# Scale rows of gate and up 1 to 3 and of down seeded into every fourth partition and copied on within SBUF, last down chunk in column halves

**Trace summary.** One profiled execution on the slowest core, in us unless ns is written; L12 is line 12 of the kernel. 1 busy time (PEld: TensorE's weight loads), 2 busy tenths in 40 slices (PEclk: granted clock), 3 DMA queues, 4 the chain that ended last, 5 costly groups with the idle time before them and its releaser, 6 DMA issues.

```text
span 166.8 us, 1747 instructions; the slowest of 8 cores (163.8 to 166.8 us)
## 1 busy us (share of the span) xinstructions
PE 160.4 (96%) x539; PEld 101.6 (61%) x539; DVE 97.5 (58%) x175; ACT 63.5 (38%) x146; POOL 37.6 (23%) x48
## 2 busy tenths in 40 slices
PE   6969999999999999999999999999999999999992
PEld 6824446466667677686778768784555566544440
DVE  1000771475893999771969846378494747859301
ACT  3100016131757957737198986215611011101100
POOL 2000000000332573915326397820000000000000
PEclk9998888888888888888888888888888888888888
DMA  5999999999999999999998089993999991000001
GB/s 108 254 293 340 343 314 357 345 352 342 325 312 308 289 229 351 387 288 293 271 337 297 30 252 262 325 384 100 262 294 257 307 370 57 0 0 0 0 0 63
DMA packets 13273, 40.43 MB, mean 242 GB/s; under 512 B 1296, under 2 KB 6032, under 8 KB 13008
## 3 DMA queue, kind: packets, MB, share of 16 engines
q1 hardware_dynamic: 13120, 40.20, 76.4%
q10 hardware_dynamic: 144, 0.13, 0.2%
HBM read 40.06 MB, written 0.26 MB: 242 GB/s over the span
## 4 chain that ended last, share of the span: by engine, by line
PE 86%; DMA 6%; ACT 4%; issue 1%; SPq 1%; DVE 0%; DVEq 0%; ACTq 0%
PE ps L872 47%; PE ps L934 7%; DMA raw<-in_wk 6%; PE ps L898 6%; PE ps L885 6%; PE ps L892 6%; PE ps L997 5%; PE ps L979 4%; PE ps L922 3%; ACT probs L474 2%; PE ps L1101 1%; ACT w_hi L444 1%; PE ps L1011 1%; ACT zs L513 1%; SPq L369 1%
## 5 line engine op out<-in xcount | busy, mean ns | idle before, releaser
L872 PE MATMUL ps<-raw,xT 128*128 128x448 f32 x64 | 32.7, 634 | 0.0
L410 POOL TENSOR_SCALAR probs<-probs,recip 128x128 f32<-128x128 f32 x32 | 15.2, 492 | 62.7 <-DVE recip L732 62.7
L444 ACT CAST w_hi<-raw 128x1024 fp32r<-128x1024 f32 x22 | 22.2, 1046 | 0.1
L872 PE MATMUL ps<-raw,xnT 128*128 128x512 f32 x40 | 22.2, 699 | 0.0
L398 POOL TENSOR_TENSOR w_lo<-raw,w_hi 128x1024 fp32r<-128x1024 f32 x8 | 19.1, 2390 | 8.3 <-ACT w_hi L444 8.1
L624 DVE TENSOR_TENSOR w_lo<-raw,w_hi 128x1024 fp32r<-128x1024 f32 x14 | 17.1, 1223 | 6.2 <-ACT w_hi L444 6.2
L872 PEld LDWEIGHTS ps<-raw,xT 128*128 128x128 f32 x64 | 14.0, 222 | 10.2 <-issue 8.0
L872 PE MATMUL ps<-raw,cT 128*128 128x512 f32 x32 | 16.6, 679 | 1.7 <-DMA raw<-in_wk 1.7
L647 DVE TENSOR_TENSOR raw<-raw,ps 128x448 f32<-128x448 int32 x20 | 12.1, 618 | 5.7 <-PE ps L922 5.7
L872 PE MATMUL ps<-raw,hT 128*128 128x512 f32 x28 | 15.4, 699 | 0.0
L898 PE MATMUL ps<-w_hi,o_hi 128*128 128x512 f32 x32 | 14.5, 540 | 0.0
(11 more groups left out here) (103 smaller groups left out, 214.1 us busy)
## 6 DMA issues: line engine op xcount, KB each, us to landing
raw<-in_wq SPq DMA_DIRECT2D x16, 512.0 KB, 16.7
raw<-in_wo SPq DMA_DIRECT2D x16, 512.0 KB, 18.8
raw<-in_gate_w SPq DMA_DIRECT2D x8, 448.0 KB, 12.2
raw<-in_up_w SPq DMA_DIRECT2D x8, 448.0 KB, 11.7
scale_d<-in_scales SPq DMA_DIRECT2D x2, 1792.0 KB, 14.2
raw<-in_down_w SPq DMA_DIRECT2D x6, 512.0 KB, 9.4
raw<-in_wk SPq DMA_DIRECT2D x4, 512.0 KB, 8.9
raw<-in_wv SPq DMA_DIRECT2D x4, 512.0 KB, 12.3
```

Source lines behind the costliest of these rows:

```text
L410: nc.gpsimd.tensor_scalar(probs[:, g % 2, h, :], probs[:, g % 2, h, :], recip[:, g % 2, h:h + 1], 1.0, ALU.mult, ALU.mult).then_inc(s_norm, 1)
L444: nc.scalar.copy(split_of(w_hi, p), raw_of(p)).then_inc(s_hi, 1)
L872: last = nc.tensor.matmul(out, left[WHOLE][:, p.first + i, :], raw_of(p)[:, i, :], start=(start and i == 0), stop=(stop and i == p.blocks ...
```

**Starting point.**

- time of the kernel before, median of 2 runs: 167.61 us (167.03 to 168.19)
- the profiled execution's own time: 168.69 us
- its span, slowest core (all cores: 163.8 to 166.8): 166.8 us
- mean granted clock of TensorE: 0.826 of full speed
- TensorE busy: 160.4 us (96%)
- VectorE, ScalarE, GpSimd busy: 97.5, 63.5, 37.6 us
- chain that ended last, share of TensorE: 86%
- moved by DMA: 40.43 MB, of it 40.06 MB read from HBM
- issue to landing, median: `scale_early`, `scale_middle`, `scale_d`: 21.9, 6.5, 14.2 us

**Reference program.**

```python
x = x + cross_attention(layernorm(x), ctx, ctx, mask)     # 32 query heads, 8 KV heads, d_k 128
def dequantize(w, scales, zeros):                         # one row of scales per 128 rows of w
    return (w - repeat(zeros, 128)) * repeat(scales, 128)
h = layernorm(x)                                          # per core: 128 x 512, float32
gate = silu(h @ dequantize(gate_w, gate_s, gate_z))       # gate_w int32 512 x 1792, gate_s 4 x 1792
up = h @ dequantize(up_w, up_s, up_z)
x = x + (gate * up) @ dequantize(down_w, down_s, down_z)  # down_w int32 1792 x 512, down_s 14 x 512
```

**Change tried.** The three spread chunks up 2, gate 3 and up 3 get copies in SBUF like the others, so six chunks are copied and two are spread. A copy is no longer read from HBM for all 128 partitions: a seed DMA fills every fourth partition, the queue waits for it, and three DMAs copy it within SBUF to the other partitions. The scales of down are loaded in the same way from an array of their own. The rows for spreading shrink to 32, loaded once and not twice, the zero rows are loaded once and not three times, and ScalarE casts them to `zs` in two steps instead of one. In the last down chunk, the left and the right half of the columns are summed one after the other in banks of their own, and the residual is added to the earlier chunks' sum ahead of that.

```diff
-SCALE_ROWS = 48
-SCALE_LO = 64
+SCALE_ROWS = 32
+SCALE_LO = SCALE_ROWS
 SCALE_PARTS = SCALE_LO + SCALE_ROWS
...
-COPIED_CHUNKS = [CHUNK["gate", 1], CHUNK["up", 1], CHUNK["gate", 2]]
-EARLY_COPIES, MIDDLE_COPIES = 2, 1
+COPIED_CHUNKS = [CHUNK[kind, j] for j in range(1, FC) for kind in ("gate", "up")]
+EARLY_COPIES, MIDDLE_COPIES = 2, 4
+
+SEED = 4
...
-        scale_hl = sb(top, "scale_hl", [SCALE_PARTS, DM], F32R)
+        scale_hl = sb(top, "scale_hl", [SCALE_PARTS, FW], F32R)
...
-                    sp.dma_start(zero_rows[at:at + ZERO_ROWS, :, :], io["zero_rows"]).then_inc(s_rows, 16)
-                sp.wait_ge(s_scale_0, 1)
-                for at in (0, SCALE_LO):
-                    sp.dma_start(scales[at:at + SCALE_ROWS, :], io["scales"]).then_inc(s_scales, 16)
-
-            def load_scale_copy(n):
+                sp.dma_start(zero_rows[:, :, :], io["zero_rows"]).then_inc(s_rows, 16)
+                sp.dma_start(scales[:, :], io["scales"]).then_inc(s_scales, 16)
+
+            def seed_scale_copy(n):
 
                 rows = io["scale_rows"][n].rearrange("(k n) -> k n", k=KT)
-                sp.dma_start(scale_copy(n), rows.unsqueeze(0).broadcast_to([P, KT, FW])).then_inc(s_copied[n], 16)
+                sp.dma_start(scale_copy(n)[0:P:SEED], rows.unsqueeze(0).broadcast_to([P // SEED, KT, FW])
+                             ).then_inc(s_copied[n], 16)
+
+            def spread_scale_copy(n):
+
+                sp.wait_ge(s_copied[n], 16)
+                for r in range(1, SEED):
+                    sp.dma_start(scale_copy(n)[r:P:SEED], scale_copy(n)[0:P:SEED]).then_inc(s_copied[n], 16)
 
             def wait_front():
 
...
-            def load_down_scales(n):
+            def seed_down_scales(n):
 
                 part = DOWN_PARTS[n]
-                rows = io["scales"][DOWN_BLOCKS + part.start:DOWN_BLOCKS + part.stop]
-                sp.dma_start(scale_d[:, part, :], rows.unsqueeze(0).broadcast_to([P, FT // 2, DM])
+                sp.dma_start(scale_d[0:P:SEED, part, :],
+                             io["down_scales"][part].unsqueeze(0).broadcast_to([P // SEED, FT // 2, DM])
                              ).then_inc(s_scale_d[n], 16)
+
+            def spread_down_scales(n):
+
+                part = DOWN_PARTS[n]
+                sp.wait_ge(s_scale_d[n], 16)
+                for r in range(1, SEED):
+                    sp.dma_start(scale_d[r:P:SEED, part, :], scale_d[0:P:SEED, part, :]).then_inc(s_scale_d[n], 16)
 
             sp.dma_start(ctx_in[:, :], io["ctx"]).then_inc(s_ctx, 16)
...
+                    spread_scale_copy(0)
+                if c is CHUNK["gate", 1]:
+                    spread_scale_copy(1)
                 if c is CHUNK["up", 1]:
                     wait_front()
-                    for n in range(EARLY_COPIES, len(COPIED_CHUNKS)):
-                        load_scale_copy(n)
-                if c in (CHUNK["down", 1], CHUNK["down", 2]):
-                    load_down_scales(c.index - 1)
+                    for n in (2, 3, 4):
+                        seed_scale_copy(n)
+                if c is CHUNK["up", 2]:
+                    spread_scale_copy(2)
+                    spread_scale_copy(3)
+                if c is CHUNK["gate", 3]:
+                    spread_scale_copy(4)
+                if c is CHUNK["down", 0]:
+                    seed_scale_copy(5)
+                    for n in range(len(DOWN_PARTS)):
+                        seed_down_scales(n)
+                if c is CHUNK["down", 1]:
+                    spread_scale_copy(5)
+                if c is CHUNK["down", 2]:
+                    spread_down_scales(0)
+                if c is CHUNK["down", 3]:
+                    spread_down_scales(1)
 
             sp.wait_ge(s_y, 1)
             sp.dma_start(io["out"][:, HALVES[0]], xn[:, HALVES[0]]).then_inc(s_out, 16)
...
-            nc.gpsimd.memset(scales[:, :], 0.0).then_inc(s_scale_0, 1)
...
+                nc.gpsimd.tensor_tensor(zs[low, :], zero_rows[:, 1, :].bitcast(F32), zs[0:ZERO_ROWS, :].bitcast(F32), ALU.subtract
                                         ).then_inc(s_zlo, 1)
...
+            def zero_point_hi(at):
 
                 act.wait_ge(s_zmul, 1)
-                nc.scalar.copy(zs[:, :], zero_rows[:, 1, :].bitcast(F32)).then_inc(s_zhi, 1)
+                nc.scalar.copy(zs[at:at + ZERO_ROWS, :], zero_rows[:, 1, :].bitcast(F32)).then_inc(s_zhi, 1)
 
             def scale_hi():
 
-                act.wait_ge(s_scales, 16 * 2)
-                nc.scalar.copy(scale_hl[:, :], scales[:, :]).then_inc(s_scale_hi, 1)
+                act.wait_ge(s_scales, 16)
+                nc.scalar.copy(scale_hl[0:SCALE_ROWS, :], scales[:, :]).then_inc(s_scale_hi, 1)
 
             act.preload_act_table_set("natural_log_exp_and_others")
...
-                    zero_point_hi()
+                    zero_point_hi(STACK_HI)
+                if t == ZERO_CYCLE + 1:
+                    zero_point_hi(STACK_HI2)
 
             def silu(j):
...
-                    dve.wait_ge(s_copied[n], 16)
+                    dve.wait_ge(s_copied[n], 16 * SEED)
                     factor = scale_copy(n)[:, p.first + i, :]
                 else:
-                    dve.wait_ge(s_scale_d[(b - DOWN_BLOCKS) // DOWN_PARTS[0].stop], 16)
+                    dve.wait_ge(s_scale_d[(b - DOWN_BLOCKS) // DOWN_PARTS[0].stop], 16 * SEED)
                     factor = scale_d[:, b - DOWN_BLOCKS, :]
                 nc.vector.tensor_tensor(block, block.bitcast(I32), factor, ALU.mult).then_inc(s_mul, 1)
 
...
-            for half in HALVES:
-                nc.vector.tensor_tensor(xn[:, half], ps[:, BANK_OUT, half], x_in[:, half], ALU.add).then_inc(s_y, 1)
+            dve.wait_ge(s_used, CHUNK["down", FC - 2].pieces[-1].number + 1)
+            nc.vector.tensor_tensor(x_in[:, :], ps[:, BANK_OUT, :], x_in[:, :], ALU.add).then_inc(s_x2, 1)
+            dve.wait_ge(s_x2, 1)
+            for n, half in enumerate(HALVES):
+                dve.wait_ge(s_acc, n + 1)
+                nc.vector.tensor_tensor(xn[:, half], ps[:, BANKS_Y[n], 0:DM // 2], x_in[:, half], ALU.add).then_inc(s_y, 1)
 
         @block.tensor
...
-                nc.tensor.matmul(scale_bank(b), pick[:, b:b + 1].broadcast_to([SCALE_PARTS, P]),
+                nc.tensor.matmul(scale_bank(b), pick[:, n:n + 1].broadcast_to([SCALE_PARTS, P]),
...
+                pe.wait_ge(s_zhi, 2)
                 pe.wait_ge(s_zlo, 1)
...
-            def down(j, between=None):
+            def last_down():
+
+                chunk = CHUNK["down", FC - 1]
+                first = HID_TILES[FC - 1][0]
+                pe.wait_ge(s_hT_sb, FC)
+                for n, half in enumerate(HALVES):
+                    out = ps[:, BANKS_Y[n], 0:DM // 2]
+                    for p in chunk.pieces:
+                        for i in range(p.blocks):
+                            if n == 0:
+                                pe.wait_ge(s_mul, p.scaled + i + 1)
+                            nc.tensor.matmul(out, hT[:, first + p.first + i, :], raw_of(p)[:, i, half],
+                                             start=(p.first + i == 0), stop=False)
+                    if n == 0:
+                        pe.wait_ge(s_sh, 1)
+                    nc.tensor.matmul(out, stackT_h[:, :], zs[:, FW + half.start:FW + half.stop], start=False, stop=True
+                                     ).then_inc(s_acc, 1)
+
+            def down(j):
 
                 pe.wait_ge(s_hT_sb, j + 1)
 
                 if j == 0:
                     pe.wait_ge(s_x1, 1)
                 product(ps[:, BANK_OUT, :], CHUNK["down", j], (None, None, hT[:, HID_TILES[j][0]:, :]),
-                        j == 0, False, None, between)
+                        j == 0, j == FC - 2)
 
             gate_up(0)
             gate_up(1)
@@ -1135,10 +1190,8 @@
             down(1)
             turn_hid(3)
             down(2)
-            down(3, turn_sums)
-
-            pe.wait_ge(s_sh, 1)
-            nc.tensor.matmul(ps[:, BANK_OUT, :], stackT_h[:, :], zs[:, FW:], start=False, stop=True).then_inc(s_acc, 1)
+            turn_sums()
+            last_down()
 
 
 def rope_tables():
```

More of the change, by code:

```diff
@@ L194, in build @@
             ctx_in = sb(a, "ctx_in", [P, DM])
-            scales = sb(a, "scales", [SCALE_PARTS, DM])
+            scales = sb(a, "scales", [SCALE_ROWS, FW])
             cT = sb(a, "cT", [P, KT, SEQ])
@@ L204, in build @@
             qT = sb(a, "qT", [P, 2, HPG, SEQ])
-            zero_rows = sb(a, "zero_rows", [STACK_ROWS, 2, ZERO_WIDTH], I32)
+            zero_rows = sb(a, "zero_rows", [ZERO_ROWS, 2, ZERO_WIDTH], I32)
             own_parts = sb(a, "own_parts", [STACK_ROWS, len(STACKS), COLUMN_BLOCKS])
@@ L229, in build @@
         BANKS_X = (4, 2)
+        BANKS_Y = (0, 2)
         def proj_bank(n):
@@ L279, in build @@
         s_own = sem("s_own")
-        s_scales, s_scale_0, s_scale_hi, s_scale_lo = sem("s_scales"), sem("s_scale_0"), sem("s_scale_hi"), sem("s_scale_lo")
```

(55 more changed lines are left out.)

**Forecast.** TensorE was taken to bound the kernel, busy for 10.00 of every 10 us from 100 to 160. From 167.6 us, 2.8 for 12 spread matmuls and 0.4 for a final addition came off: 164.4 us, range 163.2 to 166.6.

**Outcome.** The kernel now needs 1.1% less time.

| | before | after |
|---|---|---|
| median | 167.69 us, 10 runs | 166.19 us, 11 runs |
| ratio, 95% interval | | 0.9893 (0.9856 to 0.993) |
| profiled execution: its own time, and the span of its slowest core | 168.69, 166.8 us | 165.31, 163.5 us |
| first cast to `zs` to last addition of the output, all 8 cores | 71.20 to 71.22 us | 69.89 to 69.92 us |
| read from HBM | 40.06 MB | 35.30 MB |

What follows compares the result with a forecast made beforehand.

Steps and rivals of the forecast that it cites:

- That TensorE bounds the kernel there, and that a spread matmul costs 0.23 us on the path and not its mean of 0.62: Between 128 and 142 us, woven into the products: 12 spread matmuls go, 0.23 us each, 2.8 us, all on the path.
- That one of two final additions comes off the end, 0.4 us: After the last matmul: VectorE adds one half of the output there instead of both (0.76 us), 0.4 us less.
- That the sum is these two terms: Whole kernel: 2.8 us for 12 spread matmuls and 0.4 us for the final addition come off 167.6, giving 164.4 us.
- That the second cast to `zs` falls where ScalarE idles more: On ScalarE: a second cast to `zs`, 0.98 us like the first, two cycles later, where it idles more.
- That the DMA queue has slack, and that waiting for seeds harms nothing: DMA queue: 2.2 MB more, 7 us, fits; scales of down issued by 120.8 us, first used at 143.3.
- The rival, late copies and a stall of 5 us: Gate 3, up 3 or down copies reach VectorE late; second cast delays attention products 0.9 us; 169.5 us; no own chance.

**Why the forecast had the right direction and nearly half of its gain missing.**

The main cause of the outcome: moving 12 spread matmuls (each spreads one row of scales over the partitions) from TensorE to DMA copies took 2.76 us off the path, and the same change, by packing the scale rows for the other 8 into 64 partitions, put 1.19 us back on it. The second cast to `zs` put back another 0.28, and the shorter end took off 0.3 to 0.4. The measure is the stretch from ScalarE's first cast to `zs` to VectorE's last addition of the output. It was 71.20 us before and 69.91 after, on a core with a mean granted clock of 0.826, and within 0.03 us the same on every core.

- **That TensorE bounds the kernel there, and that a spread matmul costs 0.23 us on the path and not its mean of 0.62.** Right. The stretch behind the last spread matmul got shorter by 2.76 us, and with 96 partitions in both kernels the 12 matmuls were worth 2.75 us.
- **That one of two final additions comes off the end, 0.4 us.** Right in kind: the end went from 3.0 to 2.7 us, the page's spans being rounded to a tenth. The half-wide products cost no more than whole ones.
- **That the sum is these two terms.** This is the step that failed. It took the 8 spread matmuls that stay at their old price, though the diff takes their rows from 112 partitions to 64. At 64, the weight load no longer overlaps with the product in front, nor that of the next 128-row instruction with the spread matmul. Each visit, that is each change from 128 partitions to 64 and back, costs 0.37 to 0.44 us whether it has one spread matmul or four; there are three visits, 1.19 us. With the low parts of the rows moved to partitions 64 to 95 and nothing else, the stretch fell by 1.18 us, and the kernel took 164.26 us against 167.38 for the kernel before beside it, 3.1 us less where 3.2 were forecast. With 12 more visits at 64 partitions it took 173.85 us, and 167.35 us with the same 12 at 96. The Trainium skill has a rule that bears on this on the page "TensorEngine Tiling (Array Packing)", section "Key Properties": "Changing tiling mode (not just tile) drains the TensorE". Its list of modes, in the section "Available Configurations", goes by arrays of 128, 64 and 32 rows. That a matmul over 64 partitions changes the mode here is our reading. With it the traces agree: matmuls over 96 and 112 partitions stood among those over 128 without a pause, and 64 paid 0.4 us for each visit.
- **That the second cast to `zs` falls where ScalarE idles more.** Wrong by 0.28 us. ScalarE does idle around it (1.62 us just before the copy that precedes it), but two casts of weights and the cast of the last `o_hi`, the attention output that the next products need, stand behind it, and TensorE came for `o_hi` before it was done. With one cast, in the kernel with 96 partitions, the stretch fell from 68.73 to 68.45 us. The 0.9 us that the prediction named for this in its rival was three times too much.
- **That the DMA queue has slack, and that waiting for seeds harms nothing.** Right. The queue moved 2.1 MB more (2.2 were estimated), and VectorE waited for no load in the stretch. With every copy read whole from HBM, 42.18 MB and not 35.30, the stretch stayed at 69.9 us and the time was 165.93 us. It also means that the seeds (the DMAs that fill every fourth partition), the larger part of the diff, brought nothing at this clock; what brought the gain was the change from matmuls to copies, of either kind. At a clock near 1.00 they count: without seeds the stretch was 69.7 to 72.3 us, with them and 96 partitions 58.9 to 60.9.
- **The rival, late copies and a stall of 5 us** (by its own terms 169.4 us, not 169.5). Nothing of it at the granted clock of 0.81. It showed only near a clock of 1.00: without seeds VectorE waited 6.9 and 4.6 us on one core for the loads of down, with seeds 0.8 to 3.7 us for the copies of its scales.

The measured 1.8 us (interval 1.2 to 2.4, from the ratio) is the 1.3 us of the stretch and the 0.3 to 0.4 us of the end, within its uncertainty. The 3.3 us between the two profiled spans would have been read as a fulfilled forecast, wrongly: the first loads of weights came at different times.

**What to carry to other kernels.**

When rows are packed tighter, look at how many partitions the matmul then sums over and at what stands around it: a matmul over 64 partitions between matmuls over 128 cost 0.4 us for each visit here, more than its own 0.23 us, while 96 with zeros between cost nothing. A term that the diff doesn't seem to touch should be priced again if the shape of its instruction changes. And where the times scatter by their start, compare two traces over a stretch between two events that the chain passes on every core; here that gave hundredths of a microsecond where the spans differed by 3.

**What the runs showed of the hardware that was not expected.**

- Three partition counts of the same matmul, 448 columns wide, woven between products over 128: with 112 and with 96 two product instructions and the matmul took 1.15 us, with 64 they took 1.58 us. The 64-partition load took less time by itself (0.20 for 0.22 us). The Trainium skill says on the page "TensorE: Matmul & The Clock Gate", section "LDWEIGHTS (loading the stationary operand)", that a load's time goes by its columns and not by its rows. For the load alone the traces nearly agree; in its place between matmuls over 128 partitions, the measured 0.43 us decides.
- The penalty is there at either clock. On cores with a granted clock of 1.00, the stretch of the kernel with three copied chunks was 66.97 us at 64 partitions and 61.37 us at 96, a difference of 5.6 us where it was 6.39 at 0.826. A visit in the woven products cost 0.39 us there (1.35 us and not 0.96) and 0.43 us at 0.826.
- In the same run, cores of one chip can have 1.00 and 0.826: with 96 partitions and six copies, core 1 had a span of 141.3 us and core 4 one of 162.1 us. The time is that of the slowest core: it was 163.89 us in this run, and 151.40 us in the one run of this kernel in which no core was below 0.943.
- The clock decided whether the way in which the scales are loaded matters. At 0.81 the kernel without seeds had the same stretch as the one with them (69.9 us); at 1.00, where TensorE came for the last weights sooner, the chain of the one without seeds went through a load that took 27.91 us, and its stretch was 69.7 to 72.3 us.
